# Attention, then experts: the last batch's block attention two deep, and the expert layers begun before their gates

### Which function is being tuned?

```python
# layer 0: full attention with 8 heads on the group-normed x, mixed with a diffused v, projected
x = x + conv_attn(_gn(x), ...)
# layer 1, on tokens
t = _to_tokens(x)
t = t + window_attn(_ln_t(t), Wq, bq, Wk, bk, Wv, bv)   # each token attends to 7 neighbours
t = t + ffn(_ln_t(t), ...)
...
def ffn(x, ...):
    feat = jnp.mean(x, axis=0)                          # mean over the batches
    w = jax.nn.softmax(feat @ Wr + br, axis=-1)         # gates of 8 experts, one set per token position
    h = relu(bn(einsum('bfd,edh->bfeh', x, W1) + b1))
    h = relu(bn(einsum('bfeh,ehk->bfek', h, W2) + b2))
    y = einsum('bfeh,ehd->bfed', h, Wo) + bo
    return einsum('bfed,fe->bfd', y, w)
```

### Which lines change?

Five things move, all at the end of phase one and the start of phase two.

- The last batch's window attention gets functions of its own ("tail"): two sets of buffers and banks, so that the scores of block i go out before the turn and values of block i-1; the first norm of half 0 no longer stands behind the projection of half 1, and the second norm's half 0 is begun among the blocks.
- The raw expert weights are loaded to where their low parts will lie, and split there: five of the eight experts during the last batch's head attention, three among the blocks.
- The mix of half 0 of the last head pair is made at the end of each batch's turn and no longer at the start of the next.
- The gate block goes: the small parameters are loaded at the start of the kernel, the norm scale and shift of the experts are made among the blocks, and the first half of batch 0's tokens is loaded and split before phase one ends.
- The expert steps begin at once; the gates' softmax and turn run beside step 0, the spreads two by two in steps 1 to 8 and the last four in step 9.

```diff
-MIX_HI_AT = {2 * UNITS - 1: (0, 0), 2 * UNITS + 8: (0, 1)}
-MIX_LO_AT = {2 * UNITS: (0, 0), 2 * UNITS + 9: (0, 1)}
+MIX_HI_AT = {2 * UNITS - 1: (0, 0), 2 * UNITS + 8: (0, 1), 4 * UNITS - 2: (1, 0)}
+MIX_LO_AT = {2 * UNITS: (0, 0), 2 * UNITS + 9: (0, 1), 4 * UNITS - 1: (1, 0)}
...
+WEIGHTS_HI_AT = {2 * UNITS + 8: 0, 2 * UNITS + 12: 1, 3 * UNITS + 6: 2, 3 * UNITS + 9: 3, 3 * UNITS + 12: 4}
+WEIGHTS_LO_AT = {2 * UNITS + 9: 0, 2 * UNITS + 13: 1, 3 * UNITS + 7: 2, 3 * UNITS + 10: 3, 3 * UNITS + 13: 4}
+TAIL_WEIGHTS = (5, 6, 7)
...
+        raw_w = over("expert_w_raw", [P, E, 3, CT, C], F32, expert_w_at + 4 * E * 3 * CT * C)
...
+            def weights_lo(e):
+                pool.wait_ge(w_hi, e + 1)
+                pool.tensor_tensor(expert_w[1][:, e], raw_w[:, e], expert_w[0][:, e].bitcast(F32), ALU.subtract)
...
+            def tail_scores(j):
+                mm, k0 = block_size(j) + 2 * WIN, first_key(j)
+                pe.wait_ge(tail_y_out, j + 1)
+                if j < 2:
+                    Q[j].wait_drained(pe, B - 1, ("proj", 1))
+                else:
+                    pe.wait_ge(tail_block_out, j - 1)
+                for k in range(CT):
+                    last = pe.matmul(Q[j % 2].tile[0:mm, 0:mm], tail_qb[j % 2][:, k * P:k * P + mm], xw[:, k, k0:k0 + mm],
+                                     start=k == 0, stop=k == CT - 1)
...
+            project_mix(B - 1, 0)
+            tail_mean_of(0, 0)
+            project_mix(B - 1, 1)
+            tail_variance_of(0, 0)
+            tail_mean_of(0, 1)
+            tail_project(0)
+            tail_project_v(0)
+            for i in range(NBLK + 1):
+                if i < NBLK:
+                    tail_scores(i)
+                if i > 0:
+                    tail_turn_of(i - 1)
+                if i + 1 < NBLK:
+                    tail_project(i + 1)
+                if i == 0:
+                    tail_variance_of(0, 1)
+                if i > 0:
+                    tail_values_of(i - 1)
+                if i + 1 < NBLK:
+                    tail_project_v(i + 1)
+                if i == 6:
+                    tail_mean_of(1, 0)
+                if i == 8:
+                    tail_variance_of(1, 0)
+            pe.wait_ge(feat_in, 16)
+            pe.wait_ge(small_in, 4 * 16)
+            pe.wait_ge(tail_y_out, NBLK)
+            logits_of(T[0].tile, feat, range(NT))
+            tail_mean_of(1, 1)
+            pe.wait_ge(tail_normed, 3)
+            logits_of(T[1].tile, xw[:, :, 4:4 + N], range(NT // 2))
+            tail_variance_of(1, 1)
+            pe.wait_ge(tail_normed, 4)
+            logits_of(T[1].tile, xw[:, :, 4:4 + N], range(NT // 2, NT))
...
+                    if n in WEIGHTS_HI_AT and not ahead:
+                        weights_hi(WEIGHTS_HI_AT[n])
...
+            mix_hi(B - 1, 1, 1)
+            tail_square(0, 0)
+            tail_rstd_of(0, 0)
+            tail_square(0, 1)
+            tail_project(0)
+            for i in range(NBLK + 1):
+                if i > 0:
+                    tail_turn_of(i - 1)
+                if i < NBLK:
+                    tail_exp_of(i)
+                if i == 0:
+                    tail_rstd_of(0, 1)
+                if i + 1 < NBLK:
+                    tail_project(i + 1)
+                if i < NBLK:
+                    tail_probs_of(i)
+                if 0 < i <= len(TAIL_WEIGHTS):
+                    weights_hi(TAIL_WEIGHTS[i - 1])
+                if i == 7:
+                    tail_square(1, 0)
+            tail_rstd_of(1, 0)
+            tail_square(1, 1)
+            act.wait_ge(xf_landed, 16)
+            act.wait_ge(tail_logits, 1)
+            act.activation(x0h[:, :, :], xf[:, :, 0:HALF], ACT.Copy).then_inc(x0h_made, 1)
+            tail_rstd_of(1, 1)
...
+            residual(B - 1, 0)
             mix_on(dve, B - 1, 1, 1)
...
+            mix_lo_on(dve, B - 1, 1, 1)
+            tail_deviation(0, 0)
+            residual(B - 1, 1)
+            tail_normed_of(0, 0)
+            tail_deviation(0, 1)
+            tail_copy_v(0)
+            for i in range(NBLK + 1):
+                if i < NBLK:
+                    tail_mask(i)
+                    tail_inverse(i)
+                if i > 0:
+                    tail_residual(i - 1)
+                if i + 1 < NBLK:
+                    tail_copy_v(i + 1)
+                if i == 0:
+                    tail_normed_of(0, 1)
+                if i == 5:
+                    expert_norms()
+                if i == 6:
+                    tail_deviation(1, 0)
+            dve.wait_ge(tail_logits, 1)
+            parts = [T[k].tile[:, 0:NT * E].rearrange("p (t e) -> p t e", e=E) for k in range(2)]
+            dve.scalar_tensor_tensor(logits[:, :, :], parts[0], 1.0 / B, brb[:, :].unsqueeze(1).broadcast_to([P, NT, E]),
+                                     ALU.mult, ALU.add).then_inc(logits_out, 1)
+            tail_normed_of(1, 0)
+            tail_deviation(1, 1)
+            dve.wait_ge(x0h_made, 1)
+            dve.tensor_tensor(x0l[:, :, :], xf[:, :, 0:HALF], x0h[:, :, :].bitcast(F32), ALU.subtract).then_inc(x0l_made, 1)
+            tail_normed_of(1, 1)
+            dve.wait_ge(tail_logits, 3)
             dve.wait_ge(logits_out, 1)
...
+        SPREADS_AT = {1 + e: [2 * e, 2 * e + 1] for e in range(E)}
+        SPREADS_AT[E + 1] = list(range(2 * E, SPREADS))
...
+            def spread_gate(n):
+                m, half = n // 2, n % 2
+                gh, gl = gate_parts
+                if n < 2:
+                    pe.wait_ge(gate_parts_made, 2)
+                    pe.wait_ge(bias_split, 3)
+                else:
+                    pe.wait_ge(spread_out[half], m)
+                if m < E:
+                    one = units[:, m:m + 1].broadcast_to([E, P])
+                    pairs = ((one, gh), (one, gl))
+                else:
+                    bh, bl = (part[:, (m - E) * P:(m - E + 1) * P] for part in bias_parts)
+                    pairs = ((bh, gh), (bl, gh), (bh, gl))
+                for j, (l, g) in enumerate(pairs):
+                    last = pe.matmul(A[1][half][:, :], l, g[:, half], start=j == 0, stop=j == len(pairs) - 1)
+                last.then_inc(spread, 1)
+
             def turn(b, after):
...
+                    if not after:
+                        if step == 0:
+                            turn_gates()
+                        for n in SPREADS_AT.get(step, []):
+                            spread_gate(n)
+                        if step == E + 2:
+                            for half in range(2):
+                                pe.wait_ge(spread_out[half], SPREADS // 2)
...
-            split_x(0, 0)
+            gates()
...
```

More of the change, by code:

```diff
@@ L113, in post_stages @@
     return at
[L116 to L158, removed]
+POST = post_stages()
 ROW_TILES = ((2, 1, 0, 2, 1, 1, 2, 1, 1, 1, 0, 1, 1, 2, 0, 0),
@@ L176, with __init__ @@
 class Uses:
-    def __init__(self, ready, free, tile, keys, last_keys=None):
+    def __init__(self, ready, free, tile, keys):
         self.ready, self.free, self.tile = ready, free, tile
         self.at = {k: n for n, k in enumerate(keys)}
-        self.last = {k: n for n, k in enumerate(last_keys or keys)}
         self.per = len(keys)
     def before(self, b, key):
-        at = self.last if isinstance(b, int) and b == B - 1 else self.at
-        return b * self.per + at[key]
+        return b * self.per + self.at[key]
     def wait_free(self, eng, b, key):
@@ L318, in attention_phase @@
         pt = sq[:, 776:904]
+        tail_qb, tail_vb, tail_sm, tail_pm, tail_pt = (
+            [over(f"tail_{name}{k}", [P, n], F32, room_at + k * 4096 + at) for k in range(2)]
+            for name, n, at in (("qb", CT * P, 0), ("vb", C + 1, 1024), ("sm", P, 2080), ("pm", P, 2592), ("pt", P, 3104)))
         raw = over("window_qk_w_raw", [P, 2, CT, C + 1], F32, room_at)
@@ L616, in shift_out, with load_weights @@
                                  td[:, part, :]).then_inc(shift_in, 16)
+            def load_weights(e):
+                for which in range(3):
+                    sp.dma_start(raw_w[:, e, which], experts[which, e].rearrange("(k p) o -> p k o", p=P)).then_inc(w_in[e], 16)
             def turn(b, post, ahead):
@@ L627, in turn @@
                         stack_up(b, 1, s)
+                if not ahead:
+                    for s in range(QUAD):
+                        sp.wait_ge(stacked[s], FREE_DMA + (b + 1) * 96)
+                    for e in range(2):
+                        load_weights(e)
                 for pair in range(2, PAIRS):
@@ L895, in attend, with project_mix @@
                 last.then_inc(prob_used, 1)
[L897 to L905, removed]
+            def project_mix(b, half):
+                pe.wait_ge(mixl_made, FREE + b * 4 + half + 3)
+                n = slice(half * HALF, (half + 1) * HALF)
+                for m in range(CT):
+                    o = slice(m * P, (m + 1) * P)
+                    Q[m].wait_free(pe, b, ("proj", half))
```

(146 more changed lines are left out.)

371 lines of the change are left out of this document (197 added, 174 removed).

### What did one profiled run look like?

How to read it: one execution, slowest core, us unless ns; L and a number is a source line. 1 busy time by engine, 2 the same in 40 slices (tenths; PEclk the granted TensorE clock), 3 DMA queues, 4 the chain that set the end, 5 groups by cost and what they waited for, 6 DMA issues and landing times. The chain is left out here.

```text
span 3064.3 us, 41418 instructions
## 1 busy us (share of the span) xinstructions
PE 2842.1 (93%) x14360; PEld 1854.1 (61%) x14360; DVE 1732.8 (57%) x3134; ACT 1609.1 (53%) x2835; POOL 450.7 (15%) x327
## 2 busy tenths in 40 slices
PE   4889999999999999999999997699999999999998
PEld 3435455455455455455455444478888888888886
DVE  3554654554654655655555542256666666666665
ACT  2354554555555555555555555255555555555554
POOL 3121222222222222222222102200000000000000
PEclk9999999999999999999999998689999999999999
DMA  3012114114114114113113114100001000001000
GB/s 107 26 31 70 22 24 109 22 22 111 22 22 111 22 23 110 22 28 105 22 29 90 22 22 131 63 28 8 35 7 41 34 7 34 7 34 41 7 21 14
DMA packets 40226, 130.51 MB, mean 43 GB/s; under 512 B 6760, under 2 KB 16112, under 8 KB 34800
## 3 DMA queue, kind: packets, MB, share of 16 engines
q1 hardware_dynamic: 35840, 112.59, 13.5%
q0 software_dynamic: 4208, 15.73, 2.1%
HBM read 43.89 MB, written 33.55 MB: 25 GB/s over the span
## 5 line engine op out<-in xcount | busy, mean ns | idle before, releaser
L1337 DVE TENSOR_REDUCE row_max<-bank 128x1 f32<-128x512 f32 x1024 | 659.3, 686 | 528.0 <-PE bank L863 526.2
L1154 ACT ACTIVATE prob<-bank 128x512 f32<-128x512 f32 x1024 | 556.2, 594 | 272.2 <-PE bank L914 267.2
L893 PE MATMUL bank<-prob,v 128*32 128x512 f32 x2048 | 509.1, 619 | 0.0
L893 PE MATMUL bank<-prob,ones 128*32 128x512 f32 x2048 | 508.4, 619 | 0.0
L863 PE MATMUL bank<-stack 96*128 96x512 f32 x1024 | 426.9, 467 | 84.2 <-DVE row_max L1337 33.1
L914 PE MATMUL bank<-stack 98*128 98x512 f32 x1024 | 395.0, 455 | 29.2 <-ACT prob L1154 18.4
L863 PEld LDWEIGHTS bank<-stack 96*128 96x128 f32 x1024 | 176.7, 191 | 378.2 <-DVE row_max L1337 177.9
L1781 ACT ACTIVATE z<-z,norm_shift,norm_scale 128x512 f32<-128x512 f32 x256 | 199.4, 779 | 259.7 <-DVE h_lo L1825 259.7
L1770 ACT ACTIVATE z<-z,norm_shift,norm_scale 128x512 f32<-128x512 f32 x256 | 199.0, 777 | 223.6 <-DVE h_lo L1812 167.4
L1812 DVE TENSOR_TENSOR h_lo<-z,h_hi 128x512 fp32r<-128x512 f32 x256 | 176.5, 690 | 225.6 <-ACT h_hi L1772 225.5
L914 PEld LDWEIGHTS bank<-stack 98*128 98x128 f32 x1024 | 189.4, 193 | 129.6 <-ACT prob L1154 65.7
(11 more groups left out here) (212 smaller groups left out, 4540.6 us busy)
## 6 DMA issues: line engine op xcount, KB each, us to landing
stack<-qk_parts SPq DMA_DIRECT2D x192, 256.0 KB, 5.0
xin<-x SPq DMA_DIRECT2D x8, 1024.0 KB, 6.1
x<-x SPq DMA_DIRECT2D x8, 1024.0 KB, 4.8
tokens_after_attention<-x SPq DMA_DIRECT2D x8, 1024.0 KB, 3.8
tokens_normed<-xn_padded SPq DMA_DIRECT2D x8, 1024.0 KB, 6.6
x_normed<-tokens_normed SPq DMA_DIRECT2D x8, 1024.0 KB, 4.7
tokens<-tokens_after_attention SPq DMA_DIRECT2D x8, 1024.0 KB, 4.8
out<-tokens POOLq DMA_DIRECT2D x16, 512.0 KB, 3.2
```

Source lines behind the costliest of these rows:

```text
L893: last = pe.matmul(O[half][col:col + HD, :], ones[:, 0:HD] if i else v[:, t, h * HD:(h + 1) * HD], prob[:, u % 4, ab, :], start=t == 0, st ...
L1154: act.activation(prob[:, u % 4, ab, :], T[ab].tile[:, :], ACT.Exp, scale=HEAD_SCALE)\
L1337: dve.tensor_reduce(mx[:, h % 2, t, half:half + 1], M[half].tile[:, :], AXX, ALU.max)\
```

### How fast was the old version?

| what | before |
|---|---|
| median of three runs (lowest to highest) | 3065.79 us (3062.85 to 3066.57) |
| time of the profiled execution | 3065.96 us |
| its span | 3064.3 us |
| TensorE (PE) busy | 2842.1 us, 93% |
| VectorE (DVE) busy | 1732.8 us, 57% |
| ScalarE (ACT) busy | 1609.1 us, 53% |
| GpSimd (POOL) busy | 450.7 us, 15% |
| mean granted TensorE clock | 0.968 of full |

### Faster or slower?

Change in run time: -1.5%.

The changed kernel takes 3017.63 us (median of 4 executions, 3015.76 to 3029.86) against 3066.18 us before (median of 4, 3062.85 to 3066.96): a ratio of 0.9852, 95% interval 0.9825 to 0.9879. The profiled execution took 3017.26 us, its span is 3015.7 us, 48.6 us less than before, at a mean granted clock of 0.979 (0.968 before).

A forecast was written before the change was run, and what follows sets the result against it. No engine but chains of small operations bound the 141 us between head attention and steady expert steps; savings of 10 + 16 + 6 + 20 - 2.5, about 50 us, gave 3015 us, between 3001 and 3031.

The forecast's parts named there:

- Blocks: Last batch's nine window-attention blocks, 58.8 us: two deep, waits overlap and PE becomes the limit; 16 us off.
- 4.9 us a block: PE's work per block, from 7.5 of 10 us busy at a clock of 0.83; 44 us at that rate.
- First norm: Mix and norm up to the first mask, 22.3 us: half 0 ready early, half of each remains; 10 us off.
- The last batch's head attention: Five weight splits enter it on ACT and may hold up the exponentials: 2 to 3 us lost.
- Start of the experts: From the logits' copy to 2008.1, 39.3 us of small loads, gates, spreads and token splitting: 20 us off.
- The switch from the logits to the first matmul: The switch of phases before the expert steps, said to stay at some 5 us.
- The filling: At the beginning of the expert steps, said to stay at 3 to 5 us.
- The spreads: On PE at the start of the experts: 44 matmuls at 2.72/12 us, 10 us, said to stay.
- Second norm and logits: From the last block's residual to the logits' copy, 20.5 us: half the norm done among the blocks; 6 us off.
- Head attention before the last batch: From the start to the last batch's first row maximum: no gain forecast, 0 us.
- The case that the prediction put against itself: Split weights and loads delay the last attention tens of us; PE at half clock gains nothing: 3075 us; slower: 0.02.

### Why the total was right and its terms were not

The main cause of the gain is the window attention of the last batch: from the first block's mask to the last block's residual it took 58.8 us before and takes 32.7, 26.1 of the 48.6 us by which the profiled span fell. With the same kernel's blocks put one deep again the stretch was 46.2 us and the whole 18.6 us longer, so overlapping the blocks is worth 13.5 of it. The other 12.6 came with what the one-deep kernel still had: buffers and banks of its own, and fewer weight splits. With all eight splits put back, blocks still came 4.1 us apart, against 6.5 before; the stretch then was 51.9 us, so that at least 6.9 of the 12.6 are not the splits. In the kernel before TensorE waited for the previous block's residual ahead of each v projection, which the shared bank demands, and in the one-deep kernel that wait is gone. That the bank is the whole of the remainder is argued from those waits and not shown: no kernel shared the bank alone again, the v projection moved ahead of the turn and the copy of v from ScalarE to VectorE as well, and the clock rose from 0.75 to 0.95 over the blocks.

- **Blocks, forecast 16 us, measured 26.1.** The mechanism held: with two sets of buffers the waits overlap and TensorE became the limit, busy 30.6 of 33 us. Its idle time among the blocks fell from 18.7 to 2.4 us, and these 16.3 us alone are what was forecast. The failed step is the price of its work, 4.9 us a block, read from its busy share in a stretch at a clock of 0.83; "at full clock less", said the prediction, and gave it no number. Over all nine blocks TensorE was busy 40.3 us at a mean clock of 0.75, which is an estimated 30.3 us, or 3.4 a block, at the full one. Dense and at full clock a block takes 3.0 us.
- **First norm, forecast 10 us, measured 1.7.** The failed step is that only half a mix and half a norm would remain. A new wait took their place: the subtraction overwrites the tokens of batch 6, which a DMA is still adding to the mean over the batches, and VectorE idled 3.5 us for it. Behind the wait the clock fell to 0.66. With that DMA left out the stretch took 17.5 us in place of 22.8, a gain of 7.0 against the kernel before. Some of the wait came from the splits, whose price the prediction looked for in the head attention alone: with none left in it the same DMA started 2.0 us earlier, against the end of the last attend, the wait was 1.0 us and the stretch 18.1 us, in one trace.
- **The last batch's head attention, forecast 2.5 us lost, measured 5.1.** The splits did it: 239.1 us before, 244.2 with five splits in it, 239.5 with all of them moved out again while their loads stayed. Five traces with the splits lie from 243.3 to 245.8 us, three without from 236.1 to 239.5. The forecast had half the size; that the splits hold up the exponentials, as it said, was not shown.
- **Start of the experts, forecast 20 us, measured 11.8.** The switch from the logits to the first matmul is 1.4 us, not 5. The filling, with the first two pairs of spreads, lost 9.0, not 3 to 5. The spreads, forecast at 10 us for all, cost 8.1 in steps 3 to 8 alone, and step 9 was 8.7 too long: TensorE wanted to spread the second pair of biases, for which VectorE first had to copy the first pair, and that copy stood behind the expert's own work. The clock halved behind the wait. With the second pair put later in step 9, three steps were 5.2 us shorter, though that gain was not to be seen in the whole time (3019.6 us, median of three). With all spreads ahead of the steps, only 3.6 us were lost in this stretch: most of the 11.8 came from small loads, token split and program block taken away, not from threading the spreads.
- **Second norm and logits, forecast 6 us, measured 2.3.** Half the norm was done among the blocks, but the other half runs with TensorE at half clock (0.50 from 1920 to 1930): its four variance matmuls took 3.76 us, those of the first half, among the blocks, 1.89.
- **Head attention before the last batch, forecast 0, gained 11.6 in the profiled pair.** With the mix moved alone the last batch's first row maximum came at 1626.4 us, and at 1625.9 in the kernel before; over ten executions that kernel gained 0 to 9 us. Six kernels with the rest of the change reached that row at 1612.7 to 1627.9 us, a range in which the kernel before lies too. Turns of the same code differ, by spells of lower clock: in the last of the six to reach it the clock was 0.92 from 200 to 400 us, in the other five 0.97 to 1.00. Whether something in the change makes such spells rarer stays open. Without this term the stages add up to 36.8 us, which would have been some 3029 us.

The case that the prediction put against itself, splits that hold up the last attention for tens of us and a TensorE at half clock between dense blocks, failed in both parts: the splits cost 5 us there, and among the blocks the clock was 1.00. That 3017.63 us came out so near to 3015 is luck: two gains beyond the forecast (10 us in the blocks, 11.6 in the head attention before the last batch) offset four that fell short (first norm 8, the last batch's head attention 3, second norm and logits 4, start of the experts 8 us).

### What carries over to other kernels?

A busy time in a stretch full of waits is no price for the same work done densely: multiply it by the granted clock first, or take the price from a stretch where the engine runs without gaps at the clock it will then have. When a chain is pulled forward, list what it overwrites: the next wait can be a slow transfer that still reads the old data and that nobody had to wait for. When work is threaded into another loop, an engine that needs two round trips in one step can wait behind that step's own work on the other engine; give each step one.

### What did the hardware show that was not expected?

A multiplication of 128x32 elements on VectorE with both inputs in SBUF took 3.31 us while a weight split ran on GpSimd, and 0.19 us without; likewise a 128x1024 one at the end of the last head attention took 3.35 us beside a split and 1.23 us in the kernel before. The Trainium skill, "SBUF — State Buffer", section "SBUF: two separate sides", says that such an operation and a GpSimd one that reads SBUF exclude each other for the whole instruction; beside the splits the traces agree, to the length of the split (3.42 us). Beside another GpSimd operation they do not: in the kernel before a power of 128x32 elements, which reads SBUF too, is shown for 5.46 us, and a subtraction of 128x64 with both inputs in SBUF took its usual 0.22 us in the midst of it.

```profile
1973.34 5.46 POOL L1561 TENSOR_TENSOR norm_scale<-norm_scale,minus_half_p 128x32 f32<-128x32 f32 x1 [2.42 <-DVEq L1603]
...
1973.96 0.22 DVE L1610 TENSOR_TENSOR logits<-logits,gate_reduced 128x64 f32<-128x64 f32 x1
```

A wait of TensorE cost more than itself. In step 9 of the changed kernel it idled 2.18 us and then ran a layer in 5.42 us, at 1.2 GHz, that takes 2.72 us at 2.4. In the first norm a wait of 3.5 us for the DMA went with 5.3 us of lost time and a clock of 0.66 behind it, where it was 1.00 without the wait.

The instructions up to the last batch's first row maximum took between 1612.7 and 1627.9 us over six kernels that differ only behind them. That is as much as several of the terms above, so the stages had to be compared within the traces and not by the whole time.
